# DLRM tower: the last chunk's pair terms and h1 handled in two pieces, and b2 added inside fc2's sum

### What does this kernel compute?

```python
e = jnp.stack([tbl_f[ids[:, f]] for f in range(27)], axis=1)   # 2048 x 27 x 128, fp32
inter = jnp.einsum('bfd,bgd->bfg', e, e)[:, triu_i, triu_j]    # 351 pairs
h = jnp.concatenate([e.reshape(2048, -1), inter, dense_ctx], axis=1)   # 2048 x 3823
h = jnp.maximum(h @ W_top1 + b_top1, 0.0)                      # fc1, 512 wide
h = jnp.maximum(h @ W_top2 + b_top2, 0.0)                      # fc2, 256 wide
y = h @ W_top3                                                 # 2048 x 1
```

### What does the change do?

In the last chunk alone, the pair addition is made in two instructions (135 and 216 of the 351 columns). The first block of 128 columns is turned into the bank `xt`, the other two into `misc`, and each piece has its own copy, subtraction and semaphores. Relu is made in two halves of 256 columns; h1's turns go two into `xt`, two into `misc`, again with a copy and a subtraction per half. b2 is put into fc2's bank by an fp32 matmul with the identity, issued between the first and the later pair turns; VectorE's addition of b2 is left out, and its last operation reads PSUM. `FIRST_SHIFTS` is 5.

```diff
@@ -328,6 +331,56 @@
                     pe.wait_ge(h1t_low, c + 1)
                 for k in range(H1 // P):
                     mm = nc.tensor.matmul(bank[:, 0:H2], tl[:, k, :], w2h[:, k, :], start=False, stop=k == H1 // P - 1)
+                mm.then_inc(fc2_done, 1)
+
+            def last_pairs(m, par, c):
+
+                pe.wait_ge(pack_first, 1)
+                pe.wait_ge(h2_done, c)
+                nc.tensor.transpose(xt[:, 0, :], packed[:, 0:P], ident[:, :]).then_inc(pair_first, 1)
+                pe.wait_ge(h1_done, c)
+                nc.tensor.matmul(acc[1 - par][:, 0:H2], ident[:, :], b2[:, :], start=True, stop=False)
+                pe.wait_ge(pack_done, c + 1)
+                pe.wait_ge(dense_in, (c + 1) * (Q * 16))
+                for k in range(1, KT):
+                    tr = nc.tensor.transpose(misc_turn[:, k, :], packed[:, k * P:(k + 1) * P], ident[:, :])
+                tr.then_inc(pair_turned, 1)
+                size = [P] * (KT - 1) + [KLAST]
+                for k, n in enumerate(size):
+                    if k == 0:
+                        pe.wait_ge(pair_first_high, 1)
+                    elif k == 1:
+                        pe.wait_ge(pair_high, c + 1)
+                    nc.tensor.matmul(acc[par][:, :], th[0:n, k, :], w1h[0:n, NF + k, :], start=False, stop=False)
+                    nc.tensor.matmul(acc[par][:, :], th[0:n, k, :], w1l[0:n, NF + k, :], start=False, stop=False)
+                pe.wait_ge(pair_low, c + 1)
+                for k, n in enumerate(size):
+                    mm = nc.tensor.matmul(acc[par][:, :], tl[0:n, k, :], w1h[0:n, NF + k, :],
+                                          start=False, stop=k == KT - 1)
+                mm.then_inc(acc_done, 1)
+
+            def last_fc2(c, bank):
+
+                half = H1 // P // 2
+                bank = bank[:, 0:H2]
+                pe.wait_ge(relu_first, 1)
+                for k in range(half):
+                    tr = nc.tensor.transpose(xt[:, k, :], h1[:, k * P:(k + 1) * P], ident[:, :])
+                tr.then_inc(h1_first, 1)
+                pe.wait_ge(h1_done, c + 1)
+                for k in range(half, 2 * half):
+                    tr = nc.tensor.transpose(misc_turn[:, k, :], h1[:, k * P:(k + 1) * P], ident[:, :])
+                tr.then_inc(h1_turned, 1)
+                for k in range(2 * half):
+                    if k == 0:
+                        pe.wait_ge(h1_first_high, 1)
+                    elif k == half:
+                        pe.wait_ge(h1t_high, c + 1)
+                    nc.tensor.matmul(bank, th[:, k, :], w2h[:, k, :], start=False, stop=False)
+                    nc.tensor.matmul(bank, th[:, k, :], w2l[:, k, :], start=False, stop=False)
+                pe.wait_ge(h1t_low, c + 1)
+                for k in range(2 * half):
+                    mm = nc.tensor.matmul(bank, tl[:, k, :], w2h[:, k, :], start=False, stop=k == 2 * half - 1)
                 mm.then_inc(fc2_done, 1)
 
             def before(m, par):
...
@@ -405,10 +458,8 @@
                     elif q:
                         fc1(m, 1, [15 + q])
                 fc1(m, 1, range(15 + QUADS, NF))
-                turn_pairs(m, 1, c)
-                fc1_pairs(m, 1, c)
-                turn_h1(c)
-                fc2(c, acc[0])
+                last_pairs(m, 1, c)
+                last_fc2(c, acc[0])
 
             pe.wait_ge(ident_in, 16)
             first_chunk()
...
@@ -477,6 +528,26 @@
             def h1_copy(c):
                 act.wait_ge(h1_turned, c + 1)
                 nc.scalar.copy(th[:, :, :], misc_turn).then_inc(h1t_high, 1)
+
+            def last_pairs_high(c):
+                act.wait_ge(pair_first, 1)
+                one, rest = slice(0, 1), slice(1, KT)
+                nc.scalar.copy(th[:, one, :].rearrange("p k (t j) -> p k t j", j=Q),
+                               xt[:, one, :].rearrange("p k (j t) -> p k t j", j=Q)).then_inc(pair_first_high, 1)
+                act.wait_ge(pair_turned, c + 1)
+                nc.scalar.copy(th[:, rest, :].rearrange("p k (t j) -> p k t j", j=Q),
+                               misc_turn[:, rest, :].rearrange("p k (j t) -> p k t j", j=Q)).then_inc(pair_high, 1)
+
+            def last_h1(par, c):
+                half = H1 // 2
+                act.wait_ge(acc_done, c + 1)
+                nc.scalar.activation(h1[:, 0:half], acc[par][:, 0:half], ACT.Relu).then_inc(relu_first, 1)
+                nc.scalar.activation(h1[:, half:H1], acc[par][:, half:H1], ACT.Relu).then_inc(h1_done, 1)
+                half = H1 // P // 2
+                act.wait_ge(h1_first, 1)
+                nc.scalar.copy(th[:, 0:half, :], xt[:, 0:half, :]).then_inc(h1_first_high, 1)
+                act.wait_ge(h1_turned, c + 1)
+                nc.scalar.copy(th[:, half:2 * half, :], misc_turn[:, half:2 * half, :]).then_inc(h1t_high, 1)
 
             def chunk(m, par, first=False, last=False):
                 c = 2 * m + par
@@ -568,7 +638,7 @@
                     ins = nc.vector.tensor_tensor(d, gram[q % 2][a:a + FP, :, 1, a:a + NF].rearrange("p t g -> p g t"), d, ALU.add)
                 ins.then_inc(gram_read, 1)
 
-            def pack(c):
+            def pack(c, last=False):
                 dve.wait_ge(gram_read, (c + 1) * QUADS)
                 if not (isinstance(c, int) and c == 0):
                     dve.wait_ge(h2_done, c)
@@ -581,8 +651,13 @@
                     dve.wait_ge(pair_turned, c)
                 below = bass.AP(d_samp.tensor, d_samp.offset + DW, [list(d_samp.ap[0]), [DW, SHIFTS], [DW + 1, NF]])
                 above = bass.AP(d_samp.tensor, d_samp.offset + 1, [list(d_samp.ap[0]), [1, SHIFTS], [DW + 1, NF]])
-                nc.vector.tensor_tensor(packed[:, 0:NPAIR].rearrange("p (k f) -> p k f", f=NF), below, above,
-                                        ALU.add).then_inc(pack_done, 1)
+                pairs = packed[:, 0:NPAIR].rearrange("p (k f) -> p k f", f=NF)
+                if last:
+                    a, b = slice(0, FIRST_SHIFTS), slice(FIRST_SHIFTS, SHIFTS)
+                    nc.vector.tensor_tensor(pairs[:, a, :], below[:, a, :], above[:, a, :], ALU.add).then_inc(pack_first, 1)
+                    nc.vector.tensor_tensor(pairs[:, b, :], below[:, b, :], above[:, b, :], ALU.add).then_inc(pack_done, 1)
+                    return
+                nc.vector.tensor_tensor(pairs, below, above, ALU.add).then_inc(pack_done, 1)
 
             def pairs_low(c):
                 dve.wait_ge(pair_high, c + 1)
@@ -603,6 +678,34 @@
                 dve.wait_ge(h2_done, c + 1)
                 col = y[:, c:c + 1] if isinstance(c, int) else y[:, bass.ds(c, 1)]
                 nc.vector.scalar_tensor_tensor(h2, h2, 0.0, w3[:, :], ALU.max, ALU.mult, accum_out=col).then_inc(y_done, 1)
+
+            def last_pairs_low(c):
+                for part, bank in ((slice(0, 1), xt), (slice(1, KT), misc_turn)):
+                    if part.start == 0:
+                        dve.wait_ge(pair_first_high, 1)
+                    else:
+                        dve.wait_ge(pair_high, c + 1)
+                    low_part = nc.vector.tensor_tensor(tl[:, part, :].rearrange("p k (t j) -> p k t j", j=Q),
+                                                       bank[:, part, :].rearrange("p k (j t) -> p k t j", j=Q),
+                                                       th[:, part, :].rearrange("p k (t j) -> p k t j", j=Q).bitcast(F32),
+                                                       ALU.subtract)
+                low_part.then_inc(pair_low, 1)
+
+            def last_h1_low(c):
+                half = H1 // P // 2
+                for part, bank in ((slice(0, half), xt), (slice(half, 2 * half), misc_turn)):
+                    if part.start == 0:
+                        dve.wait_ge(h1_first_high, 1)
+                    else:
+                        dve.wait_ge(h1t_high, c + 1)
+                    low_part = nc.vector.tensor_tensor(tl[:, part, :], bank[:, part, :],
+                                                       th[:, part, :].bitcast(F32), ALU.subtract)
+                low_part.then_inc(h1t_low, 1)
+
+            def last_result(c, bank):
+                dve.wait_ge(fc2_done, c + 1)
+                nc.vector.scalar_tensor_tensor(h2, bank[:, 0:H2], 0.0, w3[:, :], ALU.max, ALU.mult,
+                                               accum_out=y[:, c:c + 1]).then_inc(y_done, 1)
 
             def chunk(m, par, first=False):
                 c = 2 * m + par
```

More of the change, by code:

```diff
@@ L34 @@
 SHIFTS = NPAIR // NF
+FIRST_SHIFTS = -(-P // NF)
 TAIL = NPAIR + DENSE + 1
@@ L120, in mlp_tower @@
         ident_in, consts_in, cleared = sem("ident_in"), sem("consts_in"), sem("cleared")
+        pack_first, pair_first, pair_first_high = sem("pack_first"), sem("pair_first"), sem("pair_first_high")
+        relu_first, h1_first, h1_first_high = sem("relu_first"), sem("h1_first"), sem("h1_first_high")
         fetch_ids_in, fetched_done = sem("fetch_ids_in"), sem("fetched_done")
```

(9 more changed lines are left out.)

### What does the profiler show before the change?

The page is one execution under the profiler, slowest core; times in us unless marked ns, Lnnn a source line. Parts: engine busy times, 40 slices in busy tenths (PEclk is TensorE's granted clock), DMA queues, the critical chain, the costliest instruction groups (busy, mean ns, idle before and its releaser), DMA issues.

```text
span 568.6 us, 12414 instructions
## 1 busy us (share of the span) xinstructions
PE 519.4 (91%) x2689; PEld 483.3 (85%) x2689; DVE 304.1 (53%) x799; ACT 252.5 (44%) x745; POOL 407.6 (72%) x429
## 2 busy tenths in 40 slices
PE   1978999899999989999998999989999999999996
PEld 0767889799898989889897998979898898988894
DVE  5785536455463645635364563635555364555664
ACT  5885434253442524444342443425344342534462
POOL 6777777777777777777777777777777777777700
PEclk9999999999999999999999999999999999999999
DMA  6883222222222222221222222222221222212100
GB/s 197 265 258 92 59 53 57 56 54 54 54 58 54 53 54 55 54 53 52 54 57 53 53 56 54 52 53 54 54 55 52 54 56 55 53 52 57 50 4 1
DMA packets 27026, 37.83 MB, mean 67 GB/s; under 512 B 14552, under 2 KB 16360, under 8 KB 26984
## 3 DMA queue, kind: packets, MB, share of 16 engines
q0 software_dynamic: 13600, 27.88, 18.7%
q1 hardware_dynamic: 8295, 9.19, 5.4%
q10 hardware_dynamic: 5088, 0.33, 0.6%
HBM read 37.35 MB, written 0.01 MB: 66 GB/s over the span
## 4 chain that ended last, share of the span: by engine, by line
PE 64%; DMA 17%; issue 9%; POOL 4%; ACT 3%; DVE 2%; POOLq 1%; ACTq 0%; DVEq 0%; SPq 0%
PE acc L272 14%; DMA rows<-in_tbl_dram,idx 13%; PE acc L273 12%; PE acc L274 12%; PE gram L285 9%; PE x_turned_bank L257 6%; POOL rows L231 4%; DMA arena<-in_w_dram 3%; PE acc L304 2%; PE acc L308 2%; PE acc L305 2%; ACT w_high L449 1%; PE misc L315 1%; PE misc L330 1%; PE misc L326 1%
## 5 line engine op out<-in xcount | busy, mean ns | idle before, releaser
L231 POOL DMA_INDIRECT rows<-in_tbl_dram,idx x425 | 407.4, 959 | 131.5 <-issue 108.6
L272 PE MATMUL acc<-w_high,x_split 128*128 128x512 f32 x432 | 197.3, 457 | 1.3 <-DVE x_split L546 1.3
L273 PE MATMUL acc<-w_low,x_split 128*128 128x512 f32 x432 | 173.1, 401 | 0.0
L274 PE MATMUL acc<-w_high,x_split 128*128 128x512 f32 x432 | 172.4, 399 | 0.0
L461 ACT ACTIVATE arena<-gram 32x108 f32<-32x108 f32 x512 | 128.9, 252 | 72.7 <-PE gram L285 60.7
L568 DVE TENSOR_TENSOR arena<-gram,arena 32x108 f32<-32x108 f32 x512 | 135.4, 265 | 31.0 <-ACT arena L461 25.2
L546 DVE TENSOR_TENSOR x_split<-x_turned_bank,x_split 128x512 fp32r<-128x512 f32 (+1 forms) x112 | 75.3, 672 | 119.1 <-ACT x_split L440 116.6
L273 PEld LDWEIGHTS acc<-w_low,x_split 128*128 128x128 f32 x432 | 134.5, 311 | 0.2
L272 PEld LDWEIGHTS acc<-w_high,x_split 128*128 128x128 f32 x432 | 132.2, 306 | 2.5 <-DVE x_split L546 1.6
L274 PEld LDWEIGHTS acc<-w_high,x_split 128*128 128x128 f32 x432 | 131.8, 305 | 0.3
L257 PE MATMUL x_turned_bank<-ident,rows 128*128 128x128 f32 x425 | 78.0, 282 | 41.5 <-DMA rows<-in_tbl_dram,idx 32.6
(11 more groups left out here) (44 smaller groups left out, 270.8 us busy)
## 6 DMA issues: line engine op xcount, KB each, us to landing
fetched_rows<-in_tbl_dram SPq DMA_DIRECT2D x896, 0.5 KB
arena<-in_w_dram SPq DMA_DIRECT2D x27, 256.0 KB, 3.5
rows<-in_tbl_dram,idx POOLq DMA_INDIRECT x425
packed<-in_dense_ctx_dram ACTq DMA_DIRECT2D x64, 2.0 KB
arena<-in_w_tail_dram SPq DMA_DIRECT2D x2, 256.0 KB, 3.6
arena<-in_W_top_dram SPq DMA_DIRECT2D x2, 256.0 KB, 5.1
arena<-in_w_tail_dram SPq DMA_DIRECT2D x1, 224.0 KB, 3.6
idx<-in_ids_dram ACTq DMA_DIRECT2D x14, 13.5 KB
```

Of the source, the lines that this page charges most:

```text
L231: nc.gpsimd.indirect_dma_start(rows[:, slot, :], None, t[f"tbl_{f}"], bass.IndirectOffsetOnAxis(ap=idx[par][:, f:f + 1], axis=0),).then_in ...
L272: nc.tensor.matmul(acc[par][:, :], xh, w1h[:, f, :], start=f == 0, stop=False)
L273: nc.tensor.matmul(acc[par][:, :], xh, w1l[:, f, :], start=False, stop=False)
L274: nc.tensor.matmul(acc[par][:, :], xl, w1h[:, f, :], start=False, stop=False)
```

### What were the times without the change?

| | |
|---|---|
| time, median of 3 runs | 570.13 us (570.03 to 570.51) |
| the profiled execution's own time | 570.44 us |
| its span in the trace | 568.6 us |
| TensorE busy | 519.4 us (91%) |
| VectorE, ScalarE busy | 304.1 us (53%), 252.5 us (44%) |
| GpSimd busy | 407.6 us (72%) |
| share of the chain that ended last: PE, DMA, ACT, DVE | 64%, 17%, 3%, 2% |
| granted TensorE clock, all 40 slices | 9 (of full speed, in tenths; 9 is 90% or more) |

### What was expected?

The prediction took the chain of waits after the last chunk's feature matmuls to set the end. Terms 0.55 + 0.75 + 0.43 gave about 1.75 us (0.3%): 568.4 us, between 567.8 and 569.2; faster by over 0.2% 0.78.

### Did it help?

The edit hardly moved the run time (-0.31%).

| | before | after |
|---|---|---|
| median of the runs of this comparison | 570.66 us (570.03 to 571.93, 6 runs) | 568.73 us (567.94 to 569.11, 6 runs) |
| profiled execution | 570.44 us | 568.93 us |
| its span | 568.6 us | 567.1 us |

The ratio is 0.9969, with a 95% interval of 0.9956 to 0.9983: 0.31% faster, which is 1.77 us of 570.66 (the two medians lie 1.93 us apart). Three runs of the kernel before were added to the three that stand ahead, hence its new median.

What follows compares the result with a forecast made beforehand.

Steps and rivals of the forecast that it cites:

- the end is one chain: After the last chunk's feature matmuls, TensorE, ScalarE and VectorE work in single file; every duration there sets the kernel's end.
- The pair stage: Last chunk's pairs: second block starts about 1.95 us after the addition began, first block's two matmuls done; 0.55 us saved.
- the smaller hand-over: In the last chunk's pairs, an allowance that raised the saving from about 0.5 to 0.55 us.
- b2, forecast 0.43 us: Behind the last fc2: VectorE's addition of b2, 0.43 us, leaves the chain of waits.
- The h1 stage: Last chunk's relu to fc2: halves take about 1.65 us, not 1.97, with four fc2 matmuls done; 0.32 + 0.46, say 0.75 us.
- The way to the other side: Five non-overlapping instructions cost 0.15 us each, fp32 matmul delays pair turns; near 570.9 us; slower 0.04, within 0.2% 0.18.

### Why was the prediction right?

It forecast 568.4 us with a gain of 1.75 us, 0.55 from the pair pieces, 0.75 from the h1 pieces and 0.43 from b2; the median was 568.73, with a gain of 1.77 us (0.97 to 2.51 by the interval of the ratio). The main cause: behind the last feature matmul nothing but the last chunk's own steps is left, and they stood in single file on the chain of waits. From the start of the last pair addition to the issue of the output's transfer, a stretch called the tail here, the trace shows 9.65 us before and 8.03 after: 1.62 us less. With one part undone at a time, the tail was 8.65 us with h1 whole, 8.55 with the pairs whole, and 8.43 with b2's addition back on VectorE: 0.62, 0.52 and 0.40 us, 1.54 in all, so the parts are nearly independent (of the 0.08 missing to 1.62, 0.05 is the delay that b2's matmul costs between the pair turns, which goes with either of the last two). That 1.77 comes so near to 1.75 is in part luck: whole runs spread by a microsecond or more, the interval is wide, and the tail gave 1.62.

- **That the end is one chain.** Right: before the change every step of the tail began within 0.06 us of the end of the one ahead, and putting any one part back lengthened the tail by nearly what its stage had saved.
- **The pair stage, forecast 0.55 us.** It saved 0.55. The reasoning held: the second block's first matmul starts 1.92 us behind the addition's start (forecast 1.95), hardly earlier than the first block's did before (2.00), but two of nine matmuls are then done: 0.08 and 0.47 us. With the pairs whole and the rest of the change kept, the tail is 0.52 us longer. The exact hit has some luck in it: the forecast's figures add up to 0.51 (0.05 earlier and two matmuls of 0.23), and the 0.04 for "the smaller hand-over" had no working. Most of what filled it is that b2's matmul held up the turns by 0.05 us in place of the 0.1 allowed.
- **b2, forecast 0.43 us.** The two VectorE operations behind fc2 began 0.45 us apart before; only one is left, and 0.45 us went. The prediction allowed, in its pair term, 0.1 us for the matmul with the identity that adds b2 between the pair turns. With that matmul left out and b2 back on VectorE, ScalarE's second pair copy starts 0.05 us earlier, so the net is 0.40 us. The fp32 matmul holds 0.43 us of the chain (from 558.10 in the trace after), but the path beside it is nearly as long: the second addition, which the later turns need anyway, ends at 558.19, and their hand-over and start follow. The Trainium skill, "FP8 and Floating Point Precision", section "TensorE Precision Notes", says that true fp32 takes four passes; the trace agrees roughly, with 0.43 us for 256 columns against 0.12 from one fp32r matmul of 256 to the next.
- **The h1 stage, forecast 0.75 us.** This term was too large: 0.62. The step that failed is that four of fc2's twelve matmuls would be done when ScalarE's copy of the second half of h1's turns ends (forecast 1.65 us behind relu's start), so that this copy sets the other eight. In the trace the second copy ends at 562.70, 1.56 us behind relu's start, when the second matmul starts; the fifth, which needs it, starts only at 563.06. It is not that copy which sets the end, but the first half's: fc2's first matmul starts 0.64 us earlier behind relu's start (1.34 against 1.98 us), since relu, turns and copy ahead of it handle half the columns each (0.38, 0.44 and 0.37 in place of 0.60, 0.66 and 0.59), and all twelve run from there without a pause. With an additional, unused ScalarE copy of 256 columns put ahead of the second half's copy the tail grew by 0.06 us, with the same copy ahead of the first half's by 0.27. The gain of cutting is then bounded by how early the first piece arrives; nothing is won in this stage for matmuls "already done".
- **The way to the other side.** The strongest counter-case priced each additional instruction at 0.15 us if the pieces did not overlap. They do: the two halves of relu take 0.38 us each but start 0.28 us apart, and the two additions start 0.34 us apart where the first lasts 0.42. The two copies of h1's halves start 0.27 us apart, but there the second also has its turns to wait for, which end just ahead of it (562.30 and 562.33); the version with the additional copy ahead of the second half's shows the same without such a wait, two copies of 0.37 and 0.38 us started 0.27 us apart (562.69 and 562.96). In these rows an instruction that waits for nothing starts before the one ahead of it has ended. The Trainium skill, "Advanced Engine Details and Errata", section "The Read-Write Bubble", states that the memory latency lies bare between instructions. The trace agrees that something is left between two copies, but it is small: the 256 columns alone account for 0.22 of the 0.27 us at 0.11 per 128 (copies of 384 and 512 columns took 0.48 and 0.59 us before, which leaves 0.15 fixed), so about 0.05 us of the fixed 0.15 is left, an estimate.

The pieces lie in two PSUM banks, so that TensorE writes one while ScalarE or VectorE reads the other: with the change, turns into `misc` at 561.86 to 562.30 and the copy out of `xt` at 562.06 to 562.43. The Trainium skill, "PSUM — Partial Sum Buffer", section "PSUM bank collisions raise a hardware error", forbids two engines on one bank and quadrant at once. A version with all pieces in one bank was not tried, so no run here shows whether the second bank is needed.

### What carries over to other kernels?

At the end of a kernel, where several engines hand one tile round, read the chain of waits: cutting a tile in two pays by as much as its first piece reaches the next engine earlier, if that engine then runs on without a pause (here h1: 0.64 us earlier, 0.62 gained); when it must pause for the second piece, by what it does meanwhile and what the second piece comes earlier than the whole did (here the pairs: 0.47 and 0.08 us). The first is shown by moving a delay from one piece to the other; the second is read from the trace, and no delay was put ahead of a pair piece. Ask in each stage which of the two holds before adding up the gain. And when a gain is a few tenths of a per cent, measure the stretch in the trace: here the tail told parts of 0.05 us apart, while the runs spread over a microsecond.

### What did the runs show beside that?

The start of the last pair addition, about 98% of the way through, lay between 556.39 and 557.66 us in the seven traces, though the code ahead of it is the same in all. That spread of 1.27 us is most of the change's gain. It fits with the whole runs: with one part undone the ratios to the kernel before were 0.9986 (h1 whole), 0.9977 (pairs whole) and 0.9976 (b2 on VectorE), with intervals that overlap that of the full change (0.9956 to 0.9983), while their tails are told apart. Where in the kernel the spread arises was not followed up.
